# Score rows stored to DRAM, segment maxima instead of full-row scans, and no partial sums

## The diff under test

ScalarE fills the row buffers in four equal chunks. Each chunk is stored to one of four score tables in DRAM, and VectorE takes from it the maxima of 16 segments of 128 columns. From the 64 maxima of a row it finds the four best and their segments; the four segments of each partition's row are gathered back from DRAM by GpSimd's indirect transfers into 512 columns, and MAX8 and FIND_INDEX8 run over those, one tile later. At the end GpSimd turns segment and place into a column number. The early products, the table of partial sums, its loads and stores are gone: the last sweep reads all 16 blocks of each slab. The scaling and splitting of the weights moves into the last sweep's first slab. The padded tiles fall away.

```diff
+NCHUNKS = 4
+CHUNK = SLABS // NCHUNKS
+SEG = 128
+SEGS = N // SEG
+CSEGS = SEGS // NCHUNKS
+ROWBUFS = 2
+STORES = 4
...
 # SyncE
+            def tile(at_tile, u, t=None):
+                row = u % ROWBUFS
+                if t is None or t >= STORES:
+                    wait_alone(sp, near_loaded[row], per_row(at_tile, u, NEAR_LOADS, NEAR_LOADS - STORES // ROWBUFS * NEAR_LOADS))
+                for i in range(NCHUNKS):
+                    wait_alone(sp, score_saved, at_tile(NCHUNKS, i + 1 + 2))
+                    here = slice(i * CHUNK * SLAB, (i + 1) * CHUNK * SLAB)
+                    sp.dma_start(scores[u][:, here], rows[row][:, here]).then_inc(row_stored[row], 16)
...
 # GpSimd
+            def keep_top(at_tile, u):
+                wait_alone(pool, place_found, at_tile(1, 1))
+                for kept, found in ((v_all, top_v), (p_all, top_p)):
+                    nc.gpsimd.tensor_copy(kept[:, ds(at_tile(1), 1), :].rearrange("p a k -> p (a k)"),
+                                          found[u % ROWBUFS][:, 0:TOPK]).then_inc(top_saved, 1)
+            def tile(at_tile, u, t=None):
+                row = u % ROWBUFS
+                if t is None or t < TILES - ROWBUFS:
+                    wait_alone(pool, score_ps, at_tile(NCHUNKS, NCHUNKS))
+                    for z2, z in ((z2_hi, z_hi), (z2_lo, z_lo)):
+                        zt = z[:, ds(at_tile(P, 2 * P), P)].bitcast(f32)
+                        nc.gpsimd.tensor_tensor(z2[:, row, :], zt, zt, ALU.add).then_inc(z2_made, 1)
+                wait_alone(pool, seg_found, at_tile(1, 1))
+                nc.gpsimd.tensor_tensor(near_i[:, row, :], top_s[row][:, 0:TOPK], seg_first[:, :],
+                                        ALU.add).then_inc(near_i_made, 1)
+                nc.gpsimd.tensor_copy(s_all[:, ds(at_tile(1), 1), :].rearrange("p a k -> p (a k)"),
+                                      top_s[row][:, 0:TOPK]).then_inc(seg_saved, 1)
+                wait_alone(pool, near_i_made, at_tile(1, 1))
+                wait_alone(pool, row_stored[row], per_row(at_tile, u, ROW_STORES, ROW_STORES))
+                for k in range(TOPK):
+                    nc.gpsimd.indirect_dma_start(
+                        near_row[:, row, k * SEG:(k + 1) * SEG], None, score_segs[u][:, :],
+                        bass.IndirectOffsetOnAxis(ap=near_i[:, row, k:k + 1], axis=0)).then_inc(near_loaded[row], 16)
+                if t is None or t:
+                    keep_top(lambda k, c=0: at_tile(k, c - k), u - 1)
...
 # VectorE
+            def places(at_tile, u):
+                row = u % ROWBUFS
+                wait_alone(dve, near_loaded[row], per_row(at_tile, u, NEAR_LOADS, NEAR_LOADS))
+                nc.vector.max(top_v[row][:, :], near_row[:, row, :]).then_inc(max_found, 1)
+                wait_alone(dve, max_found, at_tile(1, 1))
+                nc.vector.max_index(top_p[row][:, :], top_v[row][:, :], near_row[:, row, :]).then_inc(place_found, 1)
...
-                wait_alone(dve, score_saved, at_tile(NCHUNKS, NCHUNKS + 2))
-                nc.vector.max(top_v[u][:, :], rows[u][:, :]).then_inc(max_found, 1)
-                wait_alone(dve, max_found, at_tile(1, 1))
-                nc.vector.max_index(top_i[u][:, :], top_v[u][:, :], rows[u][:, :]).then_inc(row_free, 1)
+                for i in range(NCHUNKS):
+                    wait_alone(dve, score_saved, at_tile(NCHUNKS, i + 1 + 2))
+                    segs = slice(i * CSEGS, (i + 1) * CSEGS)
+                    nc.vector.tensor_reduce(
+                        seg_max[:, row, segs],
+                        rows[row][:, i * CHUNK * SLAB:(i + 1) * CHUNK * SLAB].rearrange("p (s e) -> p s e", e=SEG),
+                        AX.X, ALU.max).then_inc(seg_reduced, 1)
+                wait_alone(dve, seg_reduced, at_tile(NCHUNKS, NCHUNKS))
+                nc.vector.max(top_m[row][:, :], seg_max[:, row, :]).then_inc(seg_top, 1)
+                wait_alone(dve, seg_top, at_tile(1, 1))
+                nc.vector.max_index(top_s[row][:, :], top_m[row][:, :], seg_max[:, row, :]).then_inc(seg_found, 1)
+                if t is None or t:
+                    if t is None or t > ROWBUFS:
+                        wait_alone(dve, top_saved, at_tile(2, -2 * ROWBUFS))
+                    places(lambda k, c=0: at_tile(k, c - k), u - 1)
...
 # ScalarE, in tile
-                act.wait_ge(row_free, at_tile(1, 1))
+                    wait_alone(act, seg_reduced, at_tile(NCHUNKS, (1 - ROWBUFS) * NCHUNKS))
+                    wait_alone(act, row_stored[row], per_row(at_tile, u, ROW_STORES, 0))
...
 # TensorE
-            def early_product(dst, slab, q):
-                this = early(slab, q)
-                arrived(pe, this)
-                for c in range(QT):
-                    ins = nc.tensor.matmul(dst, w_first[:, q * QT + c, :], ring[:, this[2], c * SLAB:(c + 1) * SLAB],
-                                           start=q == 0 and c == 0, stop=q == PART_QUADS - 1 and c == QT - 1)
-                ins.then_inc(halves, HALVES)
...
+            def last_pass(slab, odd, first=False, only=False):
+                for pos in range(QUADS):
+                    if only and pos % PART_QUADS == 0:
+                        pe.wait_ge(w_lo_made, pos // PART_QUADS + 1)
+                    split_product(bank(odd), w_hi, w_lo, pos, split3(slab, pos), pos == 0, pos == QUADS - 1)
+                    if pos == PART_QUADS - 1 and not only:
+                        transposes(slab - 1, first)
...
 # VectorE, first slab of the last sweep
+            for pos in range(QUADS):
+                if pos == 0:
+                    scale_w(0)
+                if pos % PART_QUADS == 0 and pos < LAST_QUADS:
+                    if pos < LAST_QUADS - PART_QUADS:
+                        scale_w(pos // PART_QUADS + 1)
+                    low_w(pos // PART_QUADS)
+                if pos == PART_QUADS:
+                    last_places()
+                if pos == PART_QUADS + 2:
+                    sums2(slice(KNOWN_TILES, TILES))
+                if pos == PART_QUADS + 3:
+                    degrees2(slice(KNOWN_TILES, TILES))
+                    scale_w(PARTS - 1)
+                if pos == LAST_QUADS - 1:
+                    low_w(PARTS - 1)
                 low_parts(split3(0, pos))
```

More of the change, by code:

```diff
@@ L32 @@
 ROW = P // ROWS
[L33 to L44, removed]
+NCHUNKS = 4
[5 more added lines that the diff above has]
+STORES = 4
+KNOWN_TILES = TILES - PART_TILES
 LAST_QUADS = QUADS - PART_QUADS
+ROW_STORES = 16 * NCHUNKS
+NEAR_LOADS = 16 * TOPK
 EPS_LN = 1e-5
@@ L59, in build @@
     out_tiles = out.rearrange("(t p) d -> p t d", p=P)
+    score_segs = [s.rearrange("p (s e) -> (p s) e", e=SEG) for s in scores]
     hw2_tiles = hw2_table.rearrange("(t p) d -> p t d", p=P)
@@ L90, in build @@
     READS2 = len(blocks2)
-    READS3 = SLABS * PART_QUADS
-    assert READS1 % RING == 0 and READS2 % RING == 0 and PART_QUADS == RING == QT
+    READS3 = SLABS * QUADS
+    assert READS1 % RING == 0 and READS2 % RING == 0
     ADDS = QUADS - 1
-    CONSTANTS = 11 + 3 * ROWS
+    CONSTANTS = 10 + 3 * ROWS
     ADD_CREDIT = RING
@@ L167, in build @@
         z2_lo = at(r6 + 1024, "z2_lo", [P, 2, P], f32r)
[L168 to L173, removed]
+        kern = at(r6 + 2048, "kern", [P, TILES, TOPK])
+        i_all = at(r6 + 3072, "i_all", [P, TILES, TOPK])
+        jump = at(r6 + 4096, "jump", [P, TILES, TOPK - 1])
+        over = at(r6 + 4864, "over", [P, TILES, TOPK])
+        place_sum = at(r6 + 5888, "place_sum", [P, TILES, TOPK])
+        gather_i = at(r6 + 6912, "gather_i", [P, QT * TOPK], u32)
+        seg_max = sb("seg_max", [P, ROWBUFS, SEGS])
+        near_row = sb("near_row", [P, ROWBUFS, TOPK * SEG])
+        seg_first = sb("seg_first", [P, TOPK], u32)
+        near_i = sb("near_i", [P, ROWBUFS, TOPK], u32)
+        top_m = [sb(f"top_m{u}", [P, 8]) for u in range(ROWBUFS)]
+        top_s = [sb(f"top_s{u}", [P, 8], u32) for u in range(ROWBUFS)]
+        top_v = [sb(f"top_v{u}", [P, 8]) for u in range(ROWBUFS)]
+        top_p = [sb(f"top_p{u}", [P, 8], u32) for u in range(ROWBUFS)]
+        s_all = sb("s_all", [P, TILES, TOPK])
+        v_all = sb("v_all", [P, TILES, TOPK])
+        p_all = sb("p_all", [P, TILES, TOPK])
         sq_hi = sb("sq_hi", [P, SLAB], bf16)
@@ L234, in build @@
         hw2_stored = sem("hw2_stored")
-        hw2_loaded = sem("hw2_loaded")
+        hw2_loaded = [sem(f"hw2_loaded{p}") for p in range(PARTS)]
         folded = sem("folded")
@@ L263, in build @@
         score_saved = sem("score_saved")
+        seg_reduced = sem("seg_reduced")
+        row_stored = [sem(f"row_stored{u}") for u in range(ROWBUFS)]
+        seg_top = sem("seg_top")
+        seg_found = sem("seg_found")
+        seg_saved = sem("seg_saved")
+        near_i_made = sem("near_i_made")
+        near_loaded = [sem(f"near_loaded{u}") for u in range(ROWBUFS)]
         max_found = sem("max_found")
-        row_free = sem("row_free")
```

(151 more changed lines are left out.)

181 lines of the change are left out of this document (40 added, 141 removed).

## What the kernel has to compute

```python
def _lap_mul(A, x):
    d = 1.0 / jnp.sqrt(jnp.sum(A, axis=-1))
    return d[:, None] * (A @ (d[:, None] * x))
h = jnp.maximum(_layernorm(x, axis=-1), 0.0)
z = leaky_relu(_lap_mul(A, h) @ W1 + b1, negative_slope=0.1)
sq = jnp.sum(z * z, axis=-1)
d2 = jnp.maximum(sq[:, None] + sq[None, :] - 2.0 * (z @ z.T), 0.0)
S = jnp.exp(-jnp.sqrt(d2 + 1e-10) / 2.0)
S = S with all but the 4 largest entries of each row set to 0
out = x + (_lap_mul(S + A, h) @ W2 + b2)
```

## The kernel as it stood

| | us |
|---|---|
| median of 3 runs | 3104.38 (3101.08 to 3109.47) |
| profiled execution / its span | 3105.45 / 3103.6 |
| PE, DVE, ACT, POOL busy | 2668.8 (86%), 2786.3 (90%), 1332.8 (43%), 491.6 (16%) |
| DMA moved | 739.15 MB, mean 238 GB/s |
| HBM read / written | 721.55 MB / 16.78 MB |
| gather of 128 rows, issue to landing (median) | 5.5 |

### One profiled run, no edit

The page is one execution under the profiler, slowest core; times in us unless marked ns, Lnnn a source line. Parts: engine busy times, 40 slices in busy tenths (PEclk is TensorE's granted clock), DMA queues, the critical chain, the costliest instruction groups (busy, mean ns, idle before and its releaser), DMA issues.

```text
span 3103.6 us, 32701 instructions
## 1 busy us (share of the span) xinstructions
PE 2668.8 (86%) x10306; PEld 1733.9 (56%) x10306; DVE 2786.3 (90%) x1596; ACT 1332.8 (43%) x1257; POOL 491.6 (16%) x632
## 2 busy tenths in 40 slices
PE   1345677899999999888889999999999899999997
PEld 1222223344777776555556666666665476676766
DVE  7988888877988999799999999999999399999998
ACT  2220000000677776444444444444443365666664
POOL 0000000000000001000000000000000255575656
PEclk8678899999999999899999999999999999999999
DMA  9999999989898887000001111111114999999997
GB/s 363 358 360 370 367 367 358 360 332 336 327 364 337 340 338 284 29 0 0 0 28 59 70 57 71 57 69 63 59 69 172 355 356 355 356 380 355 362 358 284
DMA packets 144785, 739.15 MB, mean 238 GB/s; under 512 B 15953, under 2 KB 48978, under 8 KB 60626
## 3 DMA queue, kind: packets, MB, share of 16 engines
q1 hardware_dynamic: 126722, 714.26, 60.8%
q0 software_dynamic: 8192, 16.79, 1.8%
q10 hardware_dynamic: 9808, 7.34, 0.8%
HBM read 721.55 MB, written 16.78 MB: 238 GB/s over the span
## 4 chain that ended last, share of the span: by engine, by line
PE 34%; DVE 32%; DMA 18%; issue 9%; ACT 5%; SPq 1%; DVEq 1%; ACTq 0%; POOL 0%; POOLq 0%
DMA ring<-at_blocks 17%; DVE top_i L958 9%; DVE top_v L956 9%; PE psum L1060 8%; DVE ring_lo L867 7%; PE psum L1100 5%; PE psum L1138 4%; PE psum L1094 4%; PE psum L1095 4%; ACT row L726 3%; PE psum L1158 3%; DVE acc L836 3%; PE psum L1159 2%; PE psum L1161 2%; ACT a_hi L652 2%
## 5 line engine op out<-in xcount | busy, mean ns | idle before, releaser
L867 DVE TENSOR_TENSOR ring_lo<-ring,a_hi 128x1024 fp32r<-128x1024 f32 x672 | 793.9, 1230 | 111.1 <-ACT a_hi L652 109.0
L652 ACT ACTIVATE a_hi<-ring 128x1024 fp32r<-128x1024 f32 x672 | 673.3, 1052 | 329.9 <-DMA ring<-at_blocks 281.0
L726 ACT ACTIVATE row<-psum,nsq_col 128x2048 f32<-128x2048 f32 (+1 forms) x320 | 516.4, 1629 | 569.9 <-PE psum L1164 351.6
L836 DVE TENSOR_TENSOR acc<-acc,ring 128x2048 f32<-128x2048 f32 x224 | 513.8, 2294 | 88.2 <-DMA ring<-at_blocks 82.8
L956 DVE MAX8 top_v<-row 128x8 f32<-128x8192 f32 x64 | 555.2, 8676 | 14.7 <-POOL i_all L536 14.7
L958 DVE FIND_INDEX8 top_i<-top_v,row 128x8 uint32<-128x8192 f32 x64 | 555.8, 8685 | 0.0
L1060 PE MATMUL psum<-ring,hw 128*128 128x512 f32 x896 | 439.1, 646 | 125.9 <-DMA ring<-at_blocks 125.4
L1158 PE MATMUL psum<-z_hi 128*128 128x512 f32 x1024 | 459.7, 449 | 65.8 <-ACT row L726 65.8
L1159 PE MATMUL psum<-z_lo,z_hi 128*128 128x512 f32 x1024 | 412.9, 403 | 0.0
L1060 PEld LDWEIGHTS psum<-ring,hw 128*128 128x128 f32 x896 | 180.4, 207 | 374.4 <-issue 276.9
L561 POOL DMA_INDIRECT gat<-w_table,gather_i x256 | 357.9, 1398 | 80.0 <-issue 63.6
(11 more groups left out here) (129 smaller groups left out, 2149.1 us busy)
## 6 DMA issues: line engine op xcount, KB each, us to landing
ring<-at_blocks SPq DMA_DIRECT2D x656, 1024.0 KB, 6.7
hw_table<-hw_out ACTq DMA_DIRECT2D x4, 1024.0 KB, 9.3
gat<-w_table,gather_i POOLq DMA_INDIRECT x256, 5.5
part_in<-partials SPq DMA_DIRECT2D x16, 256.0 KB, 6.2
xs<-x SPq DMA_DIRECT2D x16, 256.0 KB, 5.7
out<-outs SPq DMA_DIRECT2D x16, 256.0 KB, 6.9
w_table<-w_all SPq DMA_DIRECT2D x3, 1024.0 KB, 9.0
partials<-part_out SPq DMA_DIRECT2D x11, 256.0 KB, 5.0
```

What stands on the lines that cost most here:

```text
L652: nc.scalar.activation(a_hi[:, (HALVES * this[2] + hf) % HIGHS, :], ring[:, this[2], hf * HALF:(hf + 1) * HALF], ACT.Copy).then_inc(hi_mad ...
L726: nc.scalar.activation(rows[u][:, start * SLAB:(start + size) * SLAB], bank(4 * upper, size), ACT.Identity, bias=nsq_col[:, ds(at_tile(1), 1)]
L836: nc.vector.tensor_tensor(acc[:, :], acc[:, :], ring[:, pos % RING, :], ALU.add).then_inc(added, 1)
L867: nc.vector.tensor_tensor(ring_lo[:, this[2], here], ring[:, this[2], here], a_hi[:, (HALVES * this[2] + hf) % HIGHS, :].bitcast(f32), ALU ...
```

## Timing with the edit

The kernel now needs 4.3% less time.

The changed kernel took 2971.0 us (median of 4 runs, 2963.1 to 2980.8) against 3102.8 us before (median of 4 runs too), a ratio of 0.957 (95% interval 0.954 to 0.961).

The account below looks back on a forecast made before the run. With VectorE's scans gone, TensorE was to bound the tile stage at 14.2 us a tile, the last sweep its reads: 3104 - 282 (earlier last sweep) + 185 (64 blocks) + 13 (first slab, start) = 3020 us, range 2975 to 3100 us.

Parts of the forecast that it names:

- VectorE's scans set the stage before: Tile stage before the change: MAX8 of 8.68 us and FIND_INDEX8 of 8.69 us set a period of 17.5 us.
- or done fast just after them: Tile stage before: the first quarter's early products, 64 blocks, cost little, hidden under VectorE's scans or finished quickly afterwards.
- TensorE becomes the limit: Tile stage after: TensorE at 14.2 us a tile exceeds VectorE's 11 to 12 us and the transfers' 12.3 us.
- TensorE's price of 14.2 us a tile: Tile stage after: about 13.9 us of TensorE work at clock 1.00, with small waits, makes 14.2 us a tile.
- the forecast 909 us: Tile stage after: 64 tiles from TensorE's first score at about 1252 us to their end at 2161 us.
- 0.3 us for waits: Tile stage after: small waits added to TensorE's about 13.9 us, giving 14.2 us a tile.
- The chain store, gather, search: Tile stage after: row store, gather and place search lie a tile behind and have slack.
- Row stores slower than reads, the rival: Tile stage after: stores at 260 GB/s make a tile 17.2 us, kernel about 3210 us; chance of slower 0.14.
- The last sweep gives back 185 us for 64 blocks and 13 us for its start: Last sweep: 64 blocks of 1.05 MB, bound by reads, cost 185 us; first-slab work and start some 13 us.
- the 9 us allowed: Between tile stage and last sweep: tiles end at 2161 us, the last sweep begins at about 2170 us.
- the 198 us: Last sweep: what is given back in all, 185 us for 64 blocks plus some 13 us for first-slab work and start.
- 1.6 us said to follow from MAX8's rate per column: Tile stage after: VectorE's four short searches over 64 and 512 columns take about 1.6 us a tile.

## Afterwards

### Why the direction was right and the size 49 us off

The main cause of the gain: in the tile stage between the second and the last sweep over A, VectorE's two scans of 8,192 columns, 8.7 us each, had held a tile at 17.5 us. With segment maxima VectorE is busy about 11 us a tile, and TensorE's matmuls set the pace at 13.3 us. The stage, from its first score matmul to the first split block of the last sweep, shrank from 1200.5 to 873.4 us: by 286 us through the segment maxima, and by 41 us because the early products, which TensorE had to finish after the last scan, are gone. From this 187.8 us went back to the last sweep, which now reads all of A. The stage began 8.2 us later, by chance, and the span fell by 131.1 us.

- *VectorE's scans set the stage before: right.* With the scans put back and the partial sums still gone, the kernel took 3267.9 us and a tile in the middle of the stage 17.5 us, as before. Its tile stage lasted 1159 us, so the segment maxima save 286 us of stage. Dropping the early products alone saves 41 us of stage and costs 188 us of last sweep, a loss of 147 us, since in the kernel before most of them ran beside scans that were the limit anyway. (The whole times differ by 297 and 169 us; they also hold the 7 and 16 us by which the stage began later in that run.) The prediction took these products as hidden under the scans "or done fast just after them"; from the last scan to the first split block the kernel before took 58 us, and the kernel without them 8 us. The sum was not harmed, as it went by the measured start of the last sweep, 2452 us.
- *TensorE becomes the limit: right, and shown by taking its work away.* With 48 instead of 64 matmuls a tile the time of a tile fell from 13.33 to 11.53 us and the kernel's to 2857.5 us. With the row stores cut to a sixteenth from the fifth tile on it did not move (2976.6 us, the same 849.6 us from first to last eviction). With both cuts a tile took 11.45 us, and VectorE was busy 373 of 400 us, so the limit behind TensorE is VectorE, not the stores.
- *TensorE's price of 14.2 us a tile: the step that failed.* It measured 13.3 us, and from the first matmul to the end of the last eviction the 64 tiles took 856.7 us, not the forecast 909 us: 52 us less, about the miss of 49 us; smaller errors elsewhere nearly cancel. The price had been worked out as 172 us of TensorE's busy time in a 200 us stretch, times the stretch's mean granted clock of 0.92, over 11.4 tiles, which is 13.9 us, plus 0.3 us for waits. The 11.4 tiles are 200 us over the period of 17.5 us; but the row of that stretch counts 746 matmuls, at 64 a tile 11.7 tiles, as TensorE's pauses are not spread evenly over it. With the right count the same working gives 13.6 us. The 0.3 us for waits did not come: TensorE waited 3.1 us in the whole stage. The last 0.3 us was not traced to one cause; the kernel before cut a tile into five chunks instead of four, and the first matmul of a chunk lasts 0.1 us longer than the others to the next start. The mean clock did not mislead by itself: over TensorE's pauses in that stretch, 26 us, it was 0.91, as in the work. The price could have been read without any of this. TensorE's timeline of the kernel before shows both prices within 12 us (start, duration, instruction, and the idle time before it):

```profile
1454.94 0.50 PE L1158 MATMUL psum<-z_hi 128*128 128x512 f32 x1 [0.26 <-ACT row L726]
1455.28 0.39 PE L1159 MATMUL psum<-z_lo,z_hi 128*128 128x512 f32 x1
1455.51 0.39 PE L1158 MATMUL psum<-z_hi 128*128 128x512 f32 x1
...
1458.22 0.50 PE L1158 MATMUL psum<-z_hi 128*128 128x512 f32 x1
...
1464.76 0.79 PE L1158 MATMUL psum<-z_hi 128*128 128x512 f32 x1 [3.87 <-ACT row L726]
1465.36 0.63 PE L1159 MATMUL psum<-z_lo,z_hi 128*128 128x512 f32 x1
1465.78 0.63 PE L1158 MATMUL psum<-z_hi 128*128 128x512 f32 x1
```

Busy time of the two pieces (columns as in the earlier trace rows; the granted clock is the third figure from the end):

```profile
1454.94:1458.22 3.28, 3.28 (x17) 2.28 (x17) 3.28 (x1) 1.00 (x1) 0.76 (x2) 1.00 0.00 0
1464.76:1468.34 3.58, 3.58 (x8) 2.81 (x9) 3.58 (x1) 1.38 (x1) 0.00 (x0) 0.50 0.00 0
```

A chunk of four banks without a long wait goes from 1454.94 to 1458.22, 3.28 us, so a tile of 16 banks 13.1 us. That was there to be read: the changed kernel measured 13.3. After an idle time of 3.87 us the matmuls start 0.42 us apart instead of 0.23, at a granted clock of 0.50 instead of 1.00: the lower of the two clock levels, 1.2 against 2.4 GHz. The Trainium skill, "TensorE: Matmul & The Clock Gate", section "What's actually happening", names these two states, with the lower one as the default that activity lifts. This trace agrees as to the two levels, with 0.42 and 0.23 us.
- *No allowance for waits was needed.* In the tile stage of the changed kernel TensorE was busy 400 of 400 us at clock 1.00. The chain store, gather, search ran a tile behind and held up neither TensorE nor VectorE (VectorE's only waits of any size there, 50.6 us of 400, were for ScalarE's evictions), as forecast.
- *Row stores slower than reads, the rival: wrong.* The stage moved 336 GB/s at a DMA share of 0.84, mostly stores, and 377 GB/s at 0.94 when fewer matmuls left it more to do, beside 361 GB/s of the reading sweep: well above the 260 GB/s that this rival supposed.
- *The last sweep gives back 185 us for 64 blocks and 13 us for its start: near, 187.8 us.* A slab of the last sweep took 37.9 us with 12 blocks before and 48.9 us with 16 after; 16 slabs make that 175 us for the 64 blocks, and 13 us are left for the rest, as forecast, though no row had been named for those 13 us. The reason was only partly right. The sweep was said to be bound by its reads alone. With VectorE's neighbour work cut to one of four the kernel took 37 us less, and with the whole work spread over every second block 31 us less; in both a slab took 46.3 us. In each slab four blocks in a row carried a neighbour step, VectorE needed about 4.1 us for each of them, and in the two slabs looked at the transfers sagged from 368 to 317 and from 390 to 345 GB/s. So some 30 to 40 of the changed kernel's 839 us of last sweep are this burst; the rest moves with the reads, at 381 GB/s once the burst is spread. Whether the kernel before paid for its burst in the same way was not tried.
- *The rest of the sum.* The change of stage took 17 us instead of the 9 us allowed (from the end of the last eviction at 2116.9 to the first split block at 2133.6 us), the last sweep gave back 10 us less than the 198 us, and the stage began 8 us later by chance: -52 + 8 - 10 + 8 = -46 us, from 3020 to 2974 us, beside a span of 2972.5 us. The four short searches took 1.8 us a tile instead of the 1.6 us said to follow from MAX8's rate per column; that rate gives 1.2 us for their 1,152 columns. It did not matter, as VectorE was not the limit.

### What to carry to other kernels

When the engine that sets a stage is relieved, the gain ends at the price of the next engine; read that price from the starts of its instructions in a stretch where it did not wait. If it has to come from busy time, divide by the work counted in that stretch and not by its length over a period. Work that was hidden under the old limit comes back at full price in another stage, so the two halves of such a change should be priced apart: here 286 us gained by the new search against 147 us lost with the early products. In this sweep, bound by transfers through a ring of four blocks, a burst of work on an engine with room on average held back the reads; spread over the blocks, the same work cost nothing that the transfers did not.

### What the runs showed of the hardware

The four bf16 matmuls of a chunk, each over another 32 of the 128 rows of the array, run side by side. TensorE's timeline, kernel after:

```profile
1800.49 1.08 PE L1190 MATMUL psum<-z_hi,z_lo 128*128 128x512 f32 x4
1801.51 0.40 PE L1195 MATMUL psum<-nsq,part_rows 32*128 32x512 bf16 x4
1801.83 0.50 PE L1187 MATMUL psum<-z_hi 128*128 128x512 f32 x1
```

From their start to that of the next matmul it is 0.32 us for four. The kernel before also had chunks of two and three banks, and there two and three such matmuls took the same 0.32 us (TensorE's timeline, kernel before, two and four):

```profile
1403.66 0.39 PE L1164 MATMUL psum<-nsq,part_rows 32*128 32x512 bf16 x2
1403.98 0.50 PE L1158 MATMUL psum<-z_hi 128*128 128x512 f32 x1
...
1417.38 0.39 PE L1164 MATMUL psum<-nsq,part_rows 32*128 32x512 bf16 x4
1417.70 0.50 PE L1158 MATMUL psum<-z_hi 128*128 128x512 f32 x1
```

By way of comparison, four fp32r matmuls over all 128 rows take about 0.92 us at 0.23 us each, a ratio of 2.9 to four at once. The Trainium skill, "TensorE: Matmul & The Clock Gate", section "Measured speedup vs the span model", gives a speedup of 3.07 for four matmuls of 32 rows and 512 columns in one array. The trace's 2.9 is near it, with the fp32r matmul as the measure of one alone.

GpSimd's issue of an indirect transfer of 128 rows took 0.96 us in the tile stage and 1.44 us in the last sweep, with the same amount of data, 128 rows of 512 bytes; the reason was not looked for:

```profile
L546 POOL DMA_INDIRECT near_row<-scores,near_i x256 | 245.8, 960 | 133.4 <-issue 67.7
...
L586 POOL DMA_INDIRECT gat<-w_table,gather_i x256 | 369.3, 1443 | 80.7 <-issue 64.7
```
